# Channel attention, its projection, a global norm and a gate joined in one stage with a pipeline over batches

## The diff under test

The four stages become one, `ffn_front_stage`. All loops over batches are written out, and turn `i` of the pipeline works on several batches: the input of batch i+1, the channel weights and the mix of batch i, the projection of batch i-2, its sum with the stream and its statistics for batch i-3. Each batch goes to DRAM and back by its own pair of DMAs. Transposes read `x_stream` and the loaded tensor directly, without a copy ahead of them. The channel products are padded to two blocks of 128, so that the two halves of the softmax become one instruction. The norm's statistics come from per-tile `bn_stats`, and the column sums of each batch are taken by PE with a column of ones; the gate's scores are computed from these column means, with the norm's scale and shift folded in. The norm is applied in one multiply and one add, 12 tiles on VectorE and 4 on GpSimd. The removed functions are those shown above; the core of the new one is:

```diff
+def ffn_front_stage(nc, x, wd, cst, scratch, vals, picks):
+    E = MOE_E
+    N = B * S * D
+    W = D + 2 * P
...
+            for b in range(B):
+                sp.wait_ge(o_ready, b + 1)
+                for c, k in KC:
+                    sp.dma_start(scratch[b, c * P:c * P + k, :], osb[0:k, b % 2, c, :]).then_inc(stored, 16)
+                sp.wait_ge(stored, 32 * (b + 1))
+                wait_from(sp, a2_in, 16 * b)
+                flat = scratch[b:b + 1].rearrange("b c n -> b (c n)").rearrange("b (t p d) -> p (b t) d", t=T, p=P)
+                sp.dma_start(a2[:, b * T:(b + 1) * T, :], flat).then_inc(a2_in, 16)
...
+            def transposed(src, b, done):
+                for t in range(T):
+                    for c, k in KC:
+                        last = tr(ps[0:k, 7, c * S + t * P:c * S + (t + 1) * P],
+                                  src[:, b * T + t, c * P:c * P + k], ident[:, :])
+                last.then_inc(done, 1)
+            def input_t(b):
+                wait_from(pe, xn_ready, 2 * b)
+                wait_from(pe, an_ready, 2 * (b - 3))
+                transposed(x, b, xT_done)
+            def mixed_t(b):
+                pe.wait_ge(a2_in, 16 * (b + 1))
+                pe.wait_ge(xn_ready, 2 * min(b + 4, B))
+                transposed(a2, b, aT_done)
...
+            def gram(b):
+                pe.wait_ge(qk_ready, b + 1)
+                for c in range(2):
+                    for t in range(T):
+                        last = mm(ps[:, 4, c * P:(c + 1) * P], qk[:, t, c * P:(c + 1) * P],
+                                  qk[:, t, D + c * P:D + (c + 1) * P], start=(t == 0), stop=(t == 1))
+                last.then_inc(gram_done, 1)
...
+            def column_sums(b):
+                pe.wait_ge(x_ready, b + 1)
+                for c, k in KC:
+                    for t in range(T):
+                        last = mm(ps[0:k, 5, SUMS + c * B + b:SUMS + c * B + b + 1],
+                                  x[:, b * T + t, c * P:c * P + k], ones[:, 0:1], start=(t == 0), stop=(t == 1))
+                last.then_inc(sums_done, 1)
+            def project_mixed(b):
+                pe.wait_ge(an_ready, 2 * b + 2)
+                for t in range(T):
+                    for c, k in FULL:
+                        last = mm(ps[:, 5, t * D:(t + 1) * D], an[0:k, c, t * P:(t + 1) * P], wp[0:k, c, :],
+                                  start=(c == 0), stop=(c == 1))
+                last.then_inc(op_done, 1)
+            pe.wait_ge(loaded, 48)
+            pe.wait_ge(padded, 1)
+            for i in range(-1, B + 3):
+                if i + 1 < B:
+                    input_t(i + 1)
+                if 0 <= i < B:
+                    gram(i)
+                if i == 2:
+                    pe.wait_ge(late_loaded, 96)
+                if 0 <= i - 2 < B:
+                    mixed_t(i - 2)
+                if i + 1 < B:
+                    project_qk(i + 1)
+                if 0 <= i < B:
+                    weights_t(i)
+                if i + 1 < B:
+                    project_v(i + 1)
+                if 0 <= i - 3 < B:
+                    column_sums(i - 3)
+                if 0 <= i - 2 < B:
+                    project_mixed(i - 2)
+                if 0 <= i < B:
+                    mix(i)
+            pe.wait_ge(mean_ready, 1)
+            mm(ps[:, 0, 0:1], ones[:, :], mv[:, 0:1], start=True, stop=True).then_inc(mean_done, 1)
+            pe.wait_ge(sq_ready, 1)
+            mm(ps[:, 1, 0:1], ones[:, :], sq[:, 0:1], start=True, stop=True).then_inc(sq_done, 1)
+            pe.wait_ge(zz_ready, 1)
+            for c, k in KC:
+                last = mm(ps[:, 2, 0:B * E], ones[0:k, :], zz[0:k, c, :, :].rearrange("p b e -> p (b e)"),
+                          start=(c == 0), stop=(c == 1))
+            last.then_inc(z_done, 1)
...
+            for i in range(-1, B + 3):
+                if i + 1 < B:
+                    input_copied(i + 1)
+                if 0 <= i < B:
+                    exps(i)
+                if 0 <= i - 2 < B:
+                    mixed_copied(i - 2)
+                if 0 <= i < B:
+                    weights_copied(i)
+                if i + 1 < B:
+                    v_copied(i + 1)
+                if 0 <= i < B:
+                    mixed(i)
+            act.wait_ge(logits_ready, 1)
+            go(g[:, :, :].rearrange("p b e -> p (b e)"), z[:, :, :].rearrange("p b e -> p (b e)"),
+               ACT.Exp).then_inc(exp_ready, 1)
+        @block.gpsimd
+        def _(pool):
+            gp = nc.gpsimd
+            pool.wait_ge(late_loaded, 96)
+            for b in range(B):
+                pool.wait_ge(xT_done, b + 1)
+                xt = x[:, b * T:(b + 1) * T, :]
+                gp.tensor_tensor(xt, xt, bo[:, :].unsqueeze(1).to_broadcast([P, T, D]), ALU.add).then_inc(xb_ready, 1)
+            half3, eps = cst["newton"][:, 0, :], cst["newton"][:, 1, :]
+            link = chain(pool, pch, 0, root_steps(False) + 1)
+            root(nc, pool, link, rt, half3, eps, var_ready, root_ready, 1, False)
+            pool.wait_ge(ac_ready, 1)
+            rest = x[:, B * T - POOL_TILES:B * T, :]
+            link(gp.tensor_tensor(rest, rest, ca[:, :].unsqueeze(1).to_broadcast([P, POOL_TILES, D]), ALU.mult))
+            gp.tensor_tensor(rest, rest, cc[:, :].unsqueeze(1).to_broadcast([P, POOL_TILES, D]), ALU.add)
+            link.finished()
...
+            def added(b):
+                dve.wait_ge(op_done, b + 1)
+                dve.wait_ge(xb_ready, b + 1)
+                xt = x[:, b * T:(b + 1) * T, :]
+                v.tensor_tensor(xt, ps[:, 5, 0:2 * D].rearrange("p (t d) -> p t d", t=T), xt,
+                                ALU.add).then_inc(x_ready, 1)
...
+            for i in range(-1, B + 3):
+                link = chain(dve, dch, max(i, 0), 3)
+                if 0 <= i < B:
+                    logits(i, link)
+                if 0 <= i - 3 < B:
+                    added(i - 3)
+                if 0 <= i < B:
+                    normed(i, link)
+                    link.finished()
+                if i + 1 < B:
+                    qk_kept(i + 1)
+                if 0 <= i - 3 < B:
+                    last = stats(i - 3)
+            link = chain(dve, sch, 0, 24)
+            link(last)
+            v.bn_aggr(mv[:, :], st[:, :, :].rearrange("p n s -> p (n s)")).then_inc(mean_ready, 1)
+            dve.wait_ge(mean_done, 1)
+            v.tensor_scalar(mean[:, 1:2], ps[:, 0, 0:1], -1.0 / P, None, ALU.mult)
+            link(v.tensor_scalar(mean[:, 0:1], ps[:, 0, 0:1], 1.0 / P, None, ALU.mult))
+            link(v.tensor_scalar(dev[:, :], mv[:, 0:1], mean[:, 0:1], None, ALU.subtract))
+            v.scalar_tensor_tensor(out=sq[:, :], in0=dev[:, :], scalar=dev[:, 0:1], in1=mv[:, 1:2], op0=ALU.mult,
+                                   op1=ALU.add).then_inc(sq_ready, 1)
+            dve.wait_ge(sq_done, 1)
+            for t in range(T):
+                last = v.tensor_scalar(rt[:, 0, t:t + 1], ps[:, 1, 0:1], N / (P * (N - 1.0)), 1e-12, ALU.mult, ALU.add)
+            link(last)
...
+            rstd = rt[:, 3, 0:1]
+            link(v.tensor_scalar(at[:, 0, :], ln_t[:, 0, :], rstd, None, ALU.mult))
+            v.tensor_scalar(at[:, 1, :], at[:, 0, :], 1.0 / S, None, ALU.mult)
+            link(v.scalar_tensor_tensor(out=ct[:, :], in0=at[:, 0, :], scalar=mean[:, 1:2], in1=ln_t[:, 1, :],
+                                        op0=ALU.mult, op1=ALU.add))
+            for c, k in KC:
+                last = v.tensor_scalar(mu[0:k, c, :], ps[0:k, 5, SUMS + c * B:SUMS + (c + 1) * B], at[0:k, 1, c:c + 1],
+                                       ct[0:k, c:c + 1], ALU.mult, ALU.add)
+            link(last)
+            for c, k in KC:
+                last = v.tensor_tensor(zz[0:k, c, :, :], mu[0:k, c, :].unsqueeze(2).to_broadcast([k, B, E]),
+                                       rw[0:k, c, :].unsqueeze(1).to_broadcast([k, B, E]), ALU.mult)
+            last.then_inc(zz_ready, 1)
+            link(v.tensor_scalar(ca[:, :], wb[:, 0, :], rstd, None, ALU.mult))
+            v.scalar_tensor_tensor(out=cc[:, :], in0=ca[:, :], scalar=mean[:, 1:2], in1=wb[:, 1, :], op0=ALU.mult,
+                                   op1=ALU.add).then_inc(ac_ready, 1)
+            over = lambda a: a.unsqueeze(2).to_broadcast([P, B, E])
+            io = iota[:, :].unsqueeze(1).to_broadcast([P, B, E])
+            dve.wait_ge(z_done, 1)
+            link(v.tensor_tensor(z[:, :, :], ps[:, 2, 0:B * E].rearrange("p (b e) -> p b e", b=B),
+                                 rb[:, :].unsqueeze(1).to_broadcast([P, B, E]), ALU.add))
+            link(v.tensor_reduce(m[:, :], z[:, :, :], AX.X, ALU.max))
+            v.tensor_tensor(z[:, :, :], z[:, :, :], over(m[:, :]), ALU.subtract).then_inc(logits_ready, 1)
+            dve.wait_ge(exp_ready, 1)
...
+            most = x[:, 0:B * T - POOL_TILES, :]
```

(170 more changed lines are left out.)

253 lines of the change are left out of this document (16 added, 237 removed).

## What the kernel has to compute

```python
def _layernorm_global(x, w, b, eps=1e-12):
    m = jnp.mean(x)
    v = jnp.var(x, ddof=1)
    return (x - m) / jnp.sqrt(v + eps) * w + b

def _attn(x, W1_w, W1_b, W2_w, W2_b):
    B, N, D = x.shape                      # 8, 256, 192
    h = N_HEAD                             # 12 heads of 16 channels
    dh = D // h
    qkv = x @ W1_w + W1_b
    Q, K, V = jnp.split(qkv, 3, axis=-1)
    q = Q.reshape(B, N, h, dh).transpose(0, 2, 3, 1)
    k = K.reshape(B, N, h, dh).transpose(0, 2, 1, 3)
    v = V.reshape(B, N, h, dh).transpose(0, 2, 3, 1)
    w = jax.nn.softmax(q @ k / jnp.sqrt(jnp.asarray(N, x.dtype)), axis=-1)
    out = (w @ v).reshape(B, N, h * dh)    # (b, channel, token) read as (b, token, channel)
    return out @ W2_w + W2_b

def _moe(x, r_w, r_b, fc_w, fc_b, proj_w, proj_b):
    scores = x @ r_w + r_b
    gate = jax.nn.softmax(jnp.mean(scores, axis=1), axis=-1)
    vals, idx = jax.lax.top_k(gate, TOP_K) # 2 of 8 experts for each batch
    ...

a = _attn(x, W1_w, W1_b, W2_w, W2_b)
x = _layernorm_global(a + x, ln1_w, ln1_b)
m = _moe(x, r_w, r_b, fc_w, fc_b, proj_w, proj_b)
x = _layernorm_global(m + x, ln2_w, ln2_b)
```

## The kernel as it stood

| | us |
|---|---|
| median of 3 runs | 2816.77 |
| lowest and highest run | 2814.27, 2822.4 |
| the profiled execution's own time | 2809.36 |
| span of its trace | 2807.5 |
| PE busy in the span | 2298.9 (82%) |
| DVE busy | 1666.9 (59%) |
| ACT busy | 1482.6 (53%) |
| POOL busy | 581.2 (21%) |

### One profiled run, no edit

One profiled execution on the slowest core, in us unless ns is written; L12 is line 12 of the kernel. 1 busy time (PEld: TensorE's weight loads), 2 busy tenths in 40 slices (PEclk: granted clock), 3 DMA queues, 4 the chain that ended last, 5 costly groups with the idle time before them and its releaser, 6 DMA issues. The chain is left out here.

```text
span 2807.5 us, 60308 instructions
## 1 busy us (share of the span) xinstructions
PE 2298.9 (82%) x17688; PEld 1829.2 (65%) x17688; DVE 1666.9 (59%) x4528; ACT 1482.6 (53%) x3068; POOL 581.2 (21%) x2121
## 2 busy tenths in 40 slices
PE   1798628999999999999999999947459927759998
PEld 0576415777777777777777777734349815549998
DVE  2566356778787787777877778632234456552221
ACT  0354205777777777777777777714114304433332
POOL 2012221323333233432334324210000011000000
PEclk9899857999999999999999999979659958979999
DMA  5431035545555455554555545200124324420000
GB/s 96 97 77 31 1 75 92 106 91 115 105 102 105 91 119 103 102 105 90 118 105 102 105 90 105 48 12 20 32 84 149 109 51 102 93 86 1 0 0 23
DMA packets 257860, 220.25 MB, mean 78 GB/s; under 512 B 75696, under 2 KB 248752, under 8 KB 257712
## 3 DMA queue, kind: packets, MB, share of 16 engines
q1 hardware_dynamic: 251952, 217.07, 36.9%
q0 software_dynamic: 768, 1.57, 0.5%
q10 hardware_dynamic: 4992, 0.02, 0.1%
HBM read 150.53 MB, written 68.03 MB: 78 GB/s over the span
## 5 line engine op out<-in xcount | busy, mean ns | idle before, releaser
L1033 DVE TENSOR_REDUCE vit_mx<-vit_ps 128x4 f32<-128x1024 f32 x384 | 467.4, 1217 | 27.9 <-PE vit_ps L556 26.0
L838 ACT ACTIVATE vit_pt<-vit_ps 128x512 f32<-128x512 f32 x768 | 416.9, 595 | 102.9 <-PE vit_ps L577 100.4
L669 PE MATMUL vit_ps<-vit_w,vit_hid 128*128 128x192 f32 x1536 | 293.4, 335 | 0.6 <-ACT vit_hid L868 0.6
L669 PEld LDWEIGHTS vit_ps<-vit_w,vit_hid 128*128 128x128 f32 x1536 | 244.7, 190 | 22.5 <-issue 12.5
L556 PE MATMUL vit_ps<-vit_ks,vit_qs 48*128 48x256 f32 x1536 | 197.3, 336 | 48.1 <-DVE vit_mx L1033 31.9
L81 POOL TENSOR_TENSOR vit_rt<-vit_rt 128x2 f32<-128x2 f32 x384 | 75.0, 195 | 781.1 <-DVE vit_rt L973 761.1
L868 ACT ACTIVATE vit_hid<-vit_ps,vit_b 128x256 f32<-128x256 f32 x384 | 176.3, 476 | 111.3 <-PE vit_ps L657 102.3
L556 PEld LDWEIGHTS vit_ps<-vit_ks,vit_qs 48*128 48x128 f32 x1536 | 117.3, 189 | 151.1 <-DVE vit_mx L1033 79.7
L595 PE MATMUL vit_ps<-vit_pt,vit_va 128*32 128x256 f32 x3072 | 211.2, 393 | 0.7 <-ACT vit_pt L838 0.3
L577 PE MATMUL vit_ps<-vit_qs,vit_ks 64*128 64x256 f32 x1536 | 177.3, 300 | 1.4 <-ACT vit_pt L838 1.4
L2060 ACT ACTIVATE ex_hid<-ex_ps,ex_b 128x256 f32<-128x256 f32 x192 | 91.2, 475 | 152.0 <-PE ex_ps L2006 152.0
(11 more groups left out here) (389 smaller groups left out, 5517.5 us busy)
## 6 DMA issues: line engine op xcount, KB each, us to landing
query_key_parts<-vit_cq SPq DMA_DIRECT2D x128, 384.0 KB, 3.0
vit_qs<-query_key_parts SPq DMA_DIRECT2D x384, 96.0 KB, 3.3
vit_ks<-query_key_parts SPq DMA_DIRECT2D x384, 96.0 KB, 4.4
moe_w<-in_moe_w_dram SPq DMA_DIRECT2D x16, 768.0 KB, 4.4
moe_w<-in_moe_w_dram SPq DMA_DIRECT2D x16, 576.0 KB, 5.0
tok_qs<-query_key_parts SPq DMA_DIRECT2D x48, 96.0 KB, 3.0
tok_ks<-query_key_parts SPq DMA_DIRECT2D x48, 96.0 KB, 3.3
vit_w<-in_vit_w_dram SPq DMA_DIRECT2D x8, 576.0 KB, 3.8
```

The source lines that it names most:

```text
L669: last = mm(ps[:, 5, t * D:(t + 1) * D], hid[:, m, t * P:(t + 1) * P], w2[:, m, :], start=(m == 0), stop=(m == FC - 1))
L838: go(pt[:, hd, :, :].rearrange("p t s -> p (t s)"), ps[:, 3 + a, :], ACT.Exp, scale=SCALE).then_inc(p_ready, 1)
L1033: v.tensor_reduce(mx[:, p // HALF, p % HALF, :], ps[:, 0:2, :].rearrange("p a (t s) -> p (a t) s", t=T), AX.X, ALU.max).then_inc(mx_done, 1)
```

## Forecast, written ahead of the run

The prediction took hand-overs, loads and barriers to bound the old stages and PE the new one. Its terms, 5 + 96 + 14 + 21 = 136 us, were 78 us less than before, giving 2740 us, between 2724 and 2764.

## Timing with the edit

Change in run time: -3.3%.

The kernel takes 2724.2 us (median of four runs, 2716.22 to 2727.3) against 2816.81 us: a ratio of 0.9666, with a 95% interval of 0.9648 to 0.9684. By the ratio that is 2722.7 us, 94 us less. The prediction had the direction right, but its 2740 us was 17 us too many: the median of the runs lies on the low edge of its range, 2724 us, and the time by the ratio 1.3 us under it.

The account below looks back on a forecast made before the run.

Parts of the forecast that it names:

- PE would set the pace: In the joined pipeline: PE bounds the stage, at 12 us a batch, with ScalarE's and VectorE's work fitting beside it.
- That no engine was full in any old stage: In the four replaced stages, 214.6 us together: no engine full, PE busy for 72%, 47%, 5% and 73%.
- The pipeline's price: Joined stage before the tail: 96 us of PE work, 12 us a batch, plus 14 us of waits at its end.
- the wait for weights: Ahead of the pipeline: a wait of 5.2 us that stays, entered in the sum as 5 us.
- The attention: PE's attention work in each pipeline batch: 68.82/8 = 8.6 us, from the first old stage.
- The column sums: Eight added narrow matmuls per pipeline batch: about 1.4 us at full clock, from 331 ns each at half clock.
- The waits at the end: Behind the pipeline's last batch: 14 us, made of 10 us for its DRAM trip and some 4 us of softmax.
- The last batch's trip through DRAM: Behind the last batch: 10 us of waiting, under the 16.0 us that the whole tensor waited before.
- The softmax: Behind the last batch: some 4 us of softmax left exposed.
- The tail: End of the joined stage: 21 us, from norm stops 8.9, two applying passes of 2.5 each, choosing experts 7.
- The slower rival: In the pipeline: PE stays at half clock, 24 us a batch, stage 232 us, about 2834 us; slower had 0.03.

## Looking back

### Why the prediction was right in direction and too high by 17 us

**Main cause.** The kernel gained 94 us because four stages that waited on hand-overs, a reload and a slow PE clock became one stage with less work and shorter turns, and not because projection and attention overlap. By the traces norm with gate went from 62.6 to 21.0 us, the largest piece, mostly by taking the gate from column means; attention went from 88.9 to 66.3, the projections from 44.3 to 25.7 with the column sums in them, and the wait for the reloaded tensor from 13.7 us to none. The new figures are from a variant of the joined stage in which all projections follow all attention turns; it was as fast as the change itself (ratios to the old kernel 0.9656 and 0.9666), since PE has the same work in both and little idle time in either. What both keep is the stagger inside the attention, the next batch's input ahead of this batch's softmax, which the old stage had too.

**PE would set the pace: right.** In the full turns PE is busy for 39.30 of 39.30 us at full clock, and with the value projection computed twice, 2.04 us of extra PE work in each turn, the pipeline became 15.5 us longer in the trace (7 us by the kernel's times, with about 10 us to either side).

**That no engine was full in any old stage: wrong for the gate.** The 73% read for PE there was a mean over loads, batches and the choice of experts. In the batches PE was busy for 26.14 of 26.70 us, at half clock.

**The pipeline's price: the step that failed.** It was put at 96 us of PE work and 14 us of waits, and took 91.2 us with 84.8 and 6.4: 11.2 us of the miss are work and 7.6 are waits; the wait for weights and the tail came out about half a microsecond longer each. A batch was priced at 12 us: 8.6 for attention, 2.0 for the projection, 1.4 for the column sums, or 69, 16 and 11 us for eight. Measured, attention kept PE busy for 62.2 us where it ran by itself, and the column sums added 7.8 (84.78 against 76.98 us without them), which leaves 14.8 for the projections. A full turn takes 9.83 us from start to start: 0.86 for the column sums, 1.87 for the projection with its transposes, 7.10 for attention.

The attention was the worst term. Its 8.6 us was the busy time of the old stage divided by its batches, and that time held more than the work. Two of its eight projections to queries and keys, the first and the third, ran at a lower clock (granted 0.58 and 0.63 in their stretches, 1.00 between them); the joined stage has one such, of 4.72 us:

```profile
...
1880.61 4.73 PE L1428 MATMUL ca_ps<-ca_w,ca_xn 128*128 128x384 f32 x8 [0.80 <-ACT ca_xn L1482]
...
1890.09 2.85 PE L1428 MATMUL ca_ps<-ca_w,ca_xn 128*128 128x384 f32 x8 [1.27 <-ACT ca_xn L1482]
...
1900.47 4.50 PE L1428 MATMUL ca_ps<-ca_w,ca_xn 128*128 128x384 f32 x8 [1.89 <-ACT ca_xn L1482]
...
```

And groups that end in a wait count with their whole length: the transposes of the input and of the weights kept PE busy for 0.66 and 0.50 us ahead of a wait, and in the joined turn the next group starts 0.44 and 0.22 us behind their start.

The column sums came out of a row misread. The 331 ns of one of the gate's narrow matmuls is its length, but these matmuls overlap: 32 of them keep PE busy for 7.1 us, so eight at twice the clock come to 0.89 us (an estimate from that row, 8 x 7.1 / 32 / 2), next to the measured 0.86. Halving the length gives 1.32 us, which the prediction wrote as 1.4.

**The waits at the end: the other half of that step.** The last batch's trip through DRAM was put at 10 us of idle time, a guess under a wait of 16.0 us that also held a barrier and eight times the bytes. It took 5.4 us from the end of the mix to the transposes (1961.52 to 1966.94), and PE spent more than half of it on the batch before: 2.46 us idle. The softmax, put at 4 us without a row for it, showed 2.31 us.

**The tail: right in its sum.** 21 us were forecast for norm, choice of experts and the two applying passes; it took 21.6: 8.9 us until the norm's factors are ready (8.9 forecast), 6.5 for the choice of experts (7), 5.1 for the passes (5) and 1 us up to the next stage. The first of these agrees by luck in part: the forecast took VectorE's idle time in the old norm stage, and VectorE is busy for 3.7 of the new 8.9 us. Taking the gate from column means was the tail's largest gain: with the old gate put back the stage was 27.8 us longer in the trace, of which some 3 us are passes of two engines that collide there, and the kernel 22 us slower by its times.

**The slower rival did not come about.** A pipeline at half clock would have lost 17 us; the clock stood at 0.93 over the pipeline, and only the first groups (a projection of 4.72 us, 2.85 in the next turn) and groups of the last turns, between waits, were slow (projections of the mixed values of 2.19 and 2.63 us against 1.57). But the clock was a real part of the old price: with matmuls that nobody reads in PE's waits the old projection stage ran at 0.92 instead of 0.63 and was 8.6 us shorter, with nothing else changed. The Trainium skill, in "TensorE: Matmul & The Clock Gate", section "HAM oscillation — how this bites in real kernels", tells of a kernel whose matmuls fall back to the lower clock in the waits between short groups. The trace agrees in kind, though PE waits for VectorE here and for a DMA there: the projection stage with waits of 2.31 us between its groups ran at 0.63, and with the waits filled at 0.92.

**A part that the prediction didn't see.** The old attention loop loaded ScalarE's function table in seven turns, 1.28 us each, right ahead of the copy that PE waited for. With the loop written out the load was made once and the old kernel was 7.6 us faster (3 to 12 by the interval). The Trainium skill, in "ScalarE: Activation LUTs", section "What ACT_TABLE_LOAD costs", puts the load at about 1283 ns and a whole switch, with its drain, at about 2.66 us. The trace agrees on the first, 1.28 us, and not on the second: the load starts 0.02 us behind the operation ahead of it, the next copy 0.02 us behind the load, and the turn shrank by 1.08 us without it.

**What stays open.** Of the attention's 22.6 us the written-out loop explains 7.2; the rest (merged softmax halves, no copy ahead of the transposes, another order on ScalarE) was not taken apart. Nor were the norm's passes (some 14 us of norm and gate), the projections' 10 us beyond the clock, and which part of the change, the missing barrier or the transfer by batches, removed the wait of 13.7 us.

### What to carry to other kernels

Price a pipeline's turn from groups that run back to back at the clock which the full engine will have, from start to start, and not from the busy time of a stage with gaps. Take the cost of a group from its busy time over its count: the length of one record counts twice what overlaps. And count a transfer only by what the engine has no other work for. When a fused, pipelined stage wins, test the overlap by itself: here a variant without it was as fast, so the gain came from shorter turns, less work and the missing reload. Look inside loops for work that each turn repeats, such as a table load, and see whose wait it ends.

### What the runs showed of the hardware beyond that

A busy PE isn't a fast one. In the old gate stage PE is busy for 26.14 of 26.70 us, with matmuls of 8 columns and transposes, and the clock stays at 0.50:

```profile
core 0: us, PE busy (x) PEld busy (x) DVE busy (x) ACT busy (x) POOL busy (x), PEclk, DMA share, GB/s
2054.90:2081.60 26.70, 26.14 (x120) 24.91 (x120) 4.55 (x20) 4.51 (x14) 0.00 (x0) 0.50 0.00 0
```

The projection stage of the variant without overlap, with its wider matmuls, stayed at 1.00 while busy for 22.78 of 25.70 us.

GpSimd and VectorE held each other up. GpSimd's two passes over 768 numbers a partition took 1.80 us each in the joined stage, where VectorE did small operations meanwhile, and two of these, of 64 numbers, took 0.73 and 1.07 us instead of 0.22. In the run with the old gate put back both engines made their passes at once: GpSimd's took 4.17 and 3.99 us, and VectorE's second one 4.04 instead of 2.56. The ends suggest turns and not a shared rate: VectorE's first pass ends at 1978.98, GpSimd's first 1.66 us later, VectorE's second 2.42 us after that and GpSimd's second 1.65 us after that, each a little less than a pass takes in the joined stage (2.56 and 1.80 us); and the two slow small operations of the joined stage end within 0.1 us of the end of a GpSimd pass.
